# Three bf16 identity matmuls per attention tile, between the weighted sum and the approximate scores

**Profile.** One profiled execution on the slowest core, in us unless ns is written; L12 is line 12 of the kernel. 1 busy time (PEld: TensorE's weight loads), 2 busy tenths in 40 slices (PEclk: granted clock), 3 DMA queues, 4 the chain that ended last, 5 costly groups with the idle time before them and its releaser, 6 DMA issues. The chain is left out here.

```text
span 755.5 us, 21224 instructions
## 1 busy us (share of the span) xinstructions
PE 630.0 (83%) x7161; PEld 518.2 (69%) x7162; DVE 463.8 (61%) x1579; ACT 346.7 (46%) x813; POOL 320.2 (42%) x355
## 2 busy tenths in 40 slices
PE   3761479898999889989889895999994999999994
PEld 2551157666677666766667783699994888888894
DVE  5861466778656676566765635675552666666662
ACT  2530356656554554545664432444440445555552
POOL 4530833433232331234320000057774466767775
PEclk9995577988776776766887855999997999999998
DMA  7741621221222102211000113866643344444442
GB/s 185 226 118 45 189 84 50 74 66 44 72 72 70 53 17 70 70 42 42 13 18 30 31 44 117 320 172 179 178 119 91 61 58 59 57 61 62 59 53 25
DMA packets 96025, 64.05 MB, mean 85 GB/s; under 512 B 7379, under 2 KB 87076, under 8 KB 95716
## 3 DMA queue, kind: packets, MB, share of 16 engines
q1 hardware_dynamic: 83364, 54.09, 24.5%
q0 software_dynamic: 12608, 9.26, 8.8%
HBM read 36.41 MB, written 26.91 MB: 84 GB/s over the span
## 5 line engine op out<-in xcount | busy, mean ns | idle before, releaser
L735 DVE TENSOR_REDUCE mx<-quad 128x16 f32<-128x1024 f32 x64 | 78.1, 1221 | 105.0 <-PE quad L846 105.0
L1076 POOL DMA_INDIRECT out<-ysb,number x72 | 111.8, 1553 | 59.7 <-DVE ysb L1253 42.6
L1103 ACT ACTIVATE hT<-quad,w1b 128x128 f32<-128x128 f32 x288 | 82.1, 367 | 94.4 <-PE quad L1346 94.4
L646 ACT ACTIVATE pt<-quad 128x1024 f32<-128x1024 f32 x64 | 65.4, 1022 | 102.7 <-PE quad L872 102.7
L1346 PE MATMUL quad<-xsT,w1b 128*128 128x128 f32 x576 | 79.3, 281 | 10.2 <-DVE xsT L1226 6.0
L1070 POOL DMA_INDIRECT xs_dram<-xh,slot x64 | 63.3, 989 | 54.3 <-DVE slot L1208 35.0
L885 PE MATMUL bank<-vm,pt 128*64 128x18 f32 x2048 | 83.3, 227 | 0.5 <-DVE ctxq L761 0.5
L885 PEld LDWEIGHTS bank<-vm,pt 128*64 128x64 f32 x2048 | 76.8, 158 | 9.0 <-issue 3.7
L1346 PEld LDWEIGHTS quad<-xsT,w1b 128*128 128x128 f32 x576 | 69.9, 191 | 16.2 <-issue 7.3
L1332 PE MATMUL bank<-w,hT 128*128 x576 | 77.6, 278 | 0.6 <-DVE yb L1251 0.4
L863 PEld LDWEIGHTS quad<-qm,km 32*128 32x128 f32 x1024 | 44.8, 239 | 42.4 <-issue 23.3
(11 more groups left out here) (203 smaller groups left out, 1252.9 us busy)
## 6 DMA issues: line engine op xcount, KB each, us to landing
xin<-in_x SPq DMA_DIRECT2D x32, 256.0 KB, 3.1
xs_dram<-blank SPq DMA_DIRECT2D x18, 260.0 KB, 3.7
xsl<-xs_dram SPq DMA_DIRECT2D x36, 130.0 KB, 2.3
cin<-in_ctx SPq DMA_DIRECT2D x16, 256.0 KB, 3.6
xag<-xa_dram SPq DMA_DIRECT2D x32, 128.0 KB, 2.9
x_dram<-x SPq DMA_DIRECT2D x16, 256.0 KB, 2.9
xt_dram<-x2nT SPq DMA_DIRECT2D x16, 256.0 KB, 2.7
xg<-xt_dram SPq DMA_DIRECT2D x16, 256.0 KB, 3.1
```

The source lines that it names most:

```text
L646: nc.scalar.activation(pt[:, q].rearrange("p r b c -> p r (b c)"), quad[:, :, 0:2 * P], ACT.Exp).then_inc(e_exp, 1)
L735: nc.vector.tensor_reduce(mx[:, (t + 1) % 2].rearrange("p (r n) -> p r n", r=4), quad[:, :, 0:2 * P].rearrange("p r (n k) -> p r n k", k=L ...
L1076: pool.indirect_dma_start(out, bass.IndirectOffsetOnAxis(ap=number[:, v % YB:v % YB + 1], axis=0), ysb[:, v % YB], None, compute_op=ALU.ad ...
L1103: last = nc.scalar.activation(hT[:, k, j], pair[:, k, j * P:(j + 1) * P], ACT.Gelu, bias=w1b[:, 2 * par + k, FF + j:FF + j + 1])
```

**Timings so far.**

- median of 3 runs: 754.93 us (754.87 to 758.5)
- profiled execution: 757.28 us, span 755.5 us
- PE busy: 630.0 us (83%)
- DVE busy: 463.8 us (61%)
- ACT busy: 346.7 us (46%)
- granted clock, whole span: 0.831
- attention stage: about 130 to 475 us of the span
- granted clock, 180 to 220, 220 to 260, 260 to 300, 300 to 340 us: 0.67, 0.76, 0.71, 0.67
- granted clock, 520 to 755 us: 0.97

**Computes.**

```python
xn = _ln(x, ln1_g, ln1_b)
q, k, v = jnp.split(xn @ Wqkv + bqkv, 3, axis=-1)      # 16 heads of 8
scores = jnp.einsum('bqhd,bkhd->bhqk', q, k) / jnp.sqrt(jnp.float32(dh))
attn = jax.nn.softmax(scores, axis=-1)
ctx = jnp.einsum('bhqk,bkhd->bqhd', attn, v).reshape(b, s, d)
x = x + ctx @ Wo + bo
xn2 = _ln(x, ln2_g, ln2_b)
...  # gate, one of 8 experts per token, a shared FFN, and their weighted sum
```

**Modification.** After the weighted sum of a tile TensorE waits for two counts of ScalarE (the copies of the transposes out of bank 5) and multiplies the bf16 identity by two copies of itself, 256 columns, three times, into the unused half of bank 5. Nothing reads what they write. It is done for the tiles T with 0 <= T+3 < 64.

```diff
     tps = bank[5][:, P:2 * P]
+    spare = bank[5][:, 2 * P:4 * P]
...
+            def keep_clock(T):
+
+                if valid(T + 3, NT):
+                    wait(pe, e_ct, T - 1, NT)
+                    wait(pe, e_mt, T + 2, NT)
+                    for _ in range(3):
+                        nc.tensor.matmul(spare.rearrange("p (n c) -> p n c", n=2), identb[:],
+                                         identb[:].unsqueeze(1).broadcast_to([P, 2, P]), start=True, stop=True)
+
...
                     scores_k(T, t, par if t < 3 else o)
                     weighted(g, T, t, par)
+                    keep_clock(T)
```

**Predicted.** The prediction took TensorE and its clock to bound the attention stage: 25 to 35 us gained from lifted clock, less 5 to 8 us of remaining price, left about 25 us. It forecast 730 us, range 705 to 765 us.

**Effect.** The kernel now needs 6.4% less time.

The kernel with the change took 708.26 us in the median (706.84 to 711.37), against 756.71 us for the kernel before beside it (754.87 to 759.0): ratio 0.9364, 95% interval 0.9318 to 0.941. The profiled execution took 708.43 us, its span is 706.6 us.

The account below looks back on a forecast made before the run.

Parts of the forecast that it names:

- what bounds the stage: Middle of the attention stage: TensorE at its low clock sets the pace, VectorE and ScalarE have room.
- the worth of a microsecond of low clock: Attention stage groups: lifted low-clock stretches shrink by a third, 4 to 6 us giving 1.5 to 2 us per group.
- the price of the added work: Attention tile: about 0.3 us high, 0.55 us low clock; free in 18 of some 33 tiles; 5 to 8 us remain.
- how much of the low clock would go: About 13 us of each 24 us attention group slow; a third to half lifted, 25 to 35 us over 16 groups.
- The other side: Attention stage: added columns too few to move the clock, slow tiles pay in full, about 766 us; chance of slower 0.20.

**Why the forecast of a gain was right, and why its size was only half.**

**The cause.** The whole gain is TensorE's clock. In the attention stage the kernel before runs TensorE at a mean granted clock of 0.75, that is half of the time at 1.2 GHz instead of 2.4 GHz; with three wide identity matmuls per tile it is 0.96. The stage becomes 53.2 us shorter (342.9 to 289.7 us), although TensorE has more to do. With the same three matmuls cut to 16 columns the kernel took 764.61 us (ratio 0.9967, clock 0.824): waits, order and weight loads alone bring nothing. Eight narrow ones, 0.36 us of work per tile, brought nothing either (ratio 1.0082), while one wide one of 0.28 us brought 2%. And three wide ones ahead of the exact scores, where TensorE's wait for the exponential stays for the most part (12.9 us of idle time over the execution, 19.0 us before, 4.8 us with the change), still brought 4.3%. The Trainium skill, "TensorE: Matmul & The Clock Gate", section "What's actually happening", says that the low clock is TensorE's default and that activity releases it; these runs agree in so far as more wide matmuls brought a higher mean clock (0.846, 0.920 and 0.940 with one, three and six per tile).

A gap alone does not decide either. In the kernel before, the clock fell five times between 280 and 345 us, each time one to two microseconds behind one in which TensorE was busy for only 0.22 to 0.45 us, and then stayed low for up to ten microseconds in which TensorE was busy all the time. One of these falls, in stretches of 1 us (stretch, length, busy time and instructions of PE, PEld, DVE, ACT and POOL, granted clock, DMA share, GB/s):

```profile
304.00:305.00 1.00, 0.37 (x9) 0.27 (x10) 0.03 (x1) 1.00 (x2) 0.77 (x4) 1.00 0.00 0
305.00:306.00 1.00, 0.94 (x7) 0.75 (x6) 1.00 (x1) 0.68 (x3) 0.92 (x2) 0.76 0.00 0
306.00:307.00 1.00, 1.00 (x6) 1.00 (x7) 0.88 (x4) 0.00 (x0) 1.00 (x2) 0.50 0.00 0
```

Here, just ahead of the approximate scores, the added matmuls stand. With the change TensorE still has stretches with gaps (2.87 us busy of 4), and they run at 1.00; so the busy share in the profile told the clock in neither direction.

**Right: what bounds the stage.** The prediction took TensorE at its low clock to set the pace, with room on VectorE and ScalarE. A group of four tiles went from 23.93 to 18.73 us with the same work on both of those. VectorE is busy for 15.3 us of the shorter group (82%), so not much room is left on it.

**Right: the worth of a microsecond of low clock.** It was assumed that stretches at the low level shrink by a third. In the kernel before, the group from 222.55 us holds about 13.9 us at the low level (clock 0.71, so 58% of 23.93 us), as forecast; it lost 5.2 us, 0.37 of that, with the price of the added work already taken off, so a microsecond was worth some 0.4 us. The other executions of the kernel before say the same: over 32 of them, spans of 747.5 to 769.6 us, a straight line through span against time at the low level has a slope of 0.37. One reading behind the assumption was loose: 6.19 us between weighted sums in a slow tile and 3.69 us in a fast one is not the clock alone, since the slow tile also holds 3.1 us of projections and transposes of its group and the fast one 1.1 us. The same weighted sum at 1.90 and 1.11 us is the clean comparison.

**Wrong in size: how much of the low clock would go.** This is the mis-sized term. The prediction assumed that a third to half of some 13 us per group would be lifted and the gain would be 25 to 35 us before the price (its own figures, 4 to 6 us in 16 groups at a third, give 21 to 32 us). In the profiles, the middle groups have no low stretch left: between 180 and 300 us the clock is 1.00 after the change. The low time of the whole span fell from 255 to 113 us, by 142 us where 64 to 96 us were assumed (4 to 6 us in 16 groups). At 0.37 that is 53 us; less a few microseconds of price for the added work, that is about the 48 us measured.

The rows that the prediction read do not give the amount, and it doesn't grow evenly. Mean low time by kernel is 260 to 272 us for the one before, 229 us with one wide matmul per tile, 114 us with three, 85 us with six. One per tile lifts some 40 us, the next two 115 us, three more 29 us. And half the columns of the change, put into the first two tiles of a group, which held about 10 of its 13 us at the low clock, brought 717.63 us: by its ratio, 0.9501 where the change has 0.9364, that is 78% of the gain. A likely reason is that a shorter group packs the work it must do anyway more densely, so that the clock holds by itself; that was argued, not tested.

**About right, as far as it can be told: the price of the added work.** Forecast were 0.3 us per tile at the high clock, half of it hidden in TensorE's wait for the exponential, and 5 to 8 us that remain. Three and six matmuls occupy 0.50 and 0.83 us, so three cost 0.33 us, 0.11 us each, 21 us in 64 tiles. (The Trainium skill, "TensorE: Matmul & The Clock Gate", section "Wait — 56ns, not 53.3ns?", gives columns over 2.4 GHz and 2.5 ns more, an estimate of 0.109 us for 256 columns; the trace agrees.) The time that the matmuls sat idle for the exponential ahead of the approximate scores fell over the whole execution from 19.0 to 4.8 us, so some 14 of the 21 us found room there and up to 7 us remain, an estimate. The line through the executions of before, taken on to the 114 us of low time after the change, would give a span of 701 us; measured are 706.9 us in the mean, 6 us more. That fits, but it proves little: the line is stretched far beyond its points and uncertain there by some 9 us either way, and the kernel with the three matmuls in two tiles of four lies 2 us under it. The one direct measure is the second set of three: at an equal clock of 1.00 it makes a group 0.65 us longer, 0.16 us per tile, half of what it adds.

**The other side did not come.** The forecast's way to a slower kernel was that the added columns are too few to move the clock, and slow tiles pay in full, about 766 us. One wide matmul per tile already moved it, from a mean clock of 0.821 in the kernel before beside it to 0.846.

**Open.** The same three matmuls ahead of the exact scores gave 726.86 us, 15 to 18 us more than the change. The low time is 32 us longer (146 against 114 us), which at 0.37 explains 12 us; why the clock is lower there stays open. The rest would be the price of work that fills less of a wait; that is argued, not shown. Why the dose works as unevenly as it does is open too.

**What to carry to other kernels.**

Look at the granted clock of a stage before its busy share: TensorE can be busy all the time with narrow or small matmuls and stand at half its clock, and then matmuls that compute nothing, but are wide and lie in a wait of TensorE, can pay. Price them at the high clock, put them where TensorE waits for another engine anyway, and try several doses, since the response is steep and uneven: here one per tile gave 2.0%, three 6.4%, six no more than three. A control with the same instructions and few columns tells the clock from a change of order.

**What the runs showed of the hardware that was not expected.**

The time of the unchanged kernel moves with its clock from one execution to the next: 32 executions had mean clocks of 0.804 to 0.841 and spans of 747.5 to 769.6 us. A span differs by 0.37 us for each microsecond at the low level. So two kernels of this kind are compared by several executions of each, with their clocks beside them. Whether wide matmuls also steady the time is not shown: with three per tile four executions lay within 4.5 us and with six within 1.5 us, but the four of the kernel before that were taken beside the change lay within 4.1 us too, and with one wide matmul per tile ten executions spread over 22 us.
